# Moving the first FFN's last hidden splits from VectorE to GpSimd, and reordering quantising pieces, a weight subtraction and normalisations

### What does this kernel compute?

```python
x = x + _L0_attn_ref(_layernorm(x), Wq, Wk, Wv, Wo)      # 16 heads, full softmax, rope
x = x + _L0_ffn_ref(_layernorm(x), w1, w2, w3)           # first FFN, d 256, h 704
x = x + _L1_attn_ref(_layernorm(x), wq, wk, wv, wo)      # 32 heads, window, rope
x = x + _L1_ffn_ref(_layernorm(x), w1, b1, w2, b2)       # second FFN, h 1024

def _L0_ffn_ref(x, w1, w2, w3):
    x1 = _bitlinear(x, w1)               # x @ quantize(w1).T
    x2 = _bitlinear(x, w2)
    hidden = jax.nn.sigmoid(x1) * x2
    return _bitlinear(hidden, w3)
```

### What does the change do?

The six splits of group 1 move from VectorE to GpSimd, where they stand between `rotate(3)` and `rotate(4)`. `ternary(3)` goes ahead of the normalisation of tile 0, `ternary(4)` behind the last `move_low`, and `ternary(5)` follows it there, from its place among the hidden values of group 1. `weight_low(3)` waits for the normalisations of tiles 0 and 2 ahead of the second attention. A new helper, `ln_made`, makes GpSimd wait until VectorE has scaled a tile; it is called in three places. `minus_max(0)` goes ahead of `ln_pow(2, 1)`.

```diff
--- before.py
+++ after.py
@@ -358,6 +358,10 @@
             src, dst = (xk[:, t, :], xkn[:, t, :]) if use == 0 else (x[0:rows, t, :], xn[0:rows, t, :])
             dve.tensor_scalar(dst, src, mv[0:rows, i, 0:1], rstd[0:rows, i:i + 1], ALU.subtract, ALU.mult).then_inc(xn_ready, 1)
 
+        def ln_made(e, use, t):
+
+            e.wait_ge(xn_ready, ln_index(use, t) + 1)
+
         def ln_turn(e, use, t, dst):
 
             rows = P if use == 0 else ROWS[t]
@@ -457,7 +461,7 @@
 
         def split_hidden(e, layer, g, f):
 
-            engine = pool if (layer, g) == (0, 0) else dve
+            engine = pool if layer == 0 else dve
             a, b = columns(layer, g)
             n = up_index(layer, g, f)
             size = FC0[f] if layer == 0 else P
@@ -1687,14 +1691,15 @@
             empty(48)
             ternary(2)
             after_down0(0)
+            ternary(3)
             ln_norm(e, 2, 0)
             after_down0(1)
-            ternary(3)
             move_low(0)
             ln_norm(e, 2, 2)
-            ternary(4)
             empty(50)
             move_low(2)
+            ternary(4)
+            ternary(5)
 
             rope(0)
             empty(51)
@@ -1709,13 +1714,8 @@
             rope(4)
             hidden(1, 2)
             hidden(1, 3)
-            for n in range(4):
-                split_hidden(e, 0, 1, n)
             hidden(1, 4)
-            ternary(5)
             hidden(1, 5)
-            split_hidden(e, 0, 1, 4)
-            split_hidden(e, 0, 1, 5)
             turn_max(0)
             after_down0(2)
             rope(5)
@@ -1850,20 +1850,25 @@
             ln_pow(e, 1, 2)
             for n in range(6):
                 split_hidden(e, 0, 0, n)
-            weight_low(e, 3)
             ln_pow(e, 2, 0)
             ln_pow(e, 2, 2)
+            ln_made(e, 2, 2)
+            weight_low(e, 3)
 
             rotate(0)
             weight_low(e, 4)
             rotate(1)
             ln_pow(e, 1, 1)
+            ln_made(e, 1, 1)
             rotate(2)
             weight_low(e, 5)
             rotate(3)
+            for n in range(6):
+                split_hidden(e, 0, 1, n)
             rotate(4)
+            minus_max(e, pool, 0)
             ln_pow(e, 2, 1)
-            minus_max(e, pool, 0)
+            ln_made(e, 2, 1)
             rotate(5)
             minus_max(e, pool, 1)
             normalise(e, pool, 0)
```

### What does the profiler show before the change?

One profiled execution on the slowest core, in us unless ns is written; L12 is line 12 of the kernel. 1 busy time (PEld: TensorE's weight loads), 2 busy tenths in 40 slices (PEclk: granted clock), 3 DMA queues, 4 the chain that ended last, 5 costly groups with the idle time before them and its releaser, 6 DMA issues.

```text
span 195.0 us, 4499 instructions; the slowest of 8 cores (192.4 to 195.0 us)
## 1 busy us (share of the span) xinstructions
PE 172.9 (89%) x1678; PEld 104.5 (54%) x1678; DVE 158.7 (81%) x352; ACT 102.2 (52%) x236; POOL 106.2 (54%) x105
## 2 busy tenths in 40 slices
PE   7179697899999999999999899979799987999974
PEld 2046573344545444345655455755445766888663
DVE  6475979986978777569788878799999999886894
ACT  2024789878898876277574723422405321435451
POOL 5152812059999999970555338822656774613110
PEclk9966999999999999999999999999999999999999
DMA  3839999999100000000000000220000230000001
GB/s 108 213 88 246 285 326 264 353 298 307 34 3 0 5 0 3 0 0 3 0 3 0 2 3 0 45 52 16 17 0 0 45 55 0 3 0 3 0 0 54
DMA packets 13684, 13.83 MB, mean 71 GB/s; under 512 B 5632, under 2 KB 12000, under 8 KB 13408
## 3 DMA queue, kind: packets, MB, share of 16 engines
q1 hardware_dynamic: 12960, 13.03, 23.4%
q10 hardware_dynamic: 704, 0.52, 1.3%
HBM read 12.24 MB, written 0.26 MB: 64 GB/s over the span
## 4 chain that ended last, share of the span: by engine, by line
DVE 31%; POOL 28%; PE 16%; issue 8%; ACT 1%; POOLq 0%; DVEq 0%; ACTq 0%
POOL work L1815 6%; POOL t L1813 6%; POOL t L1817 5%; PE psum L788 4%; DVE mneg L1422 2%; DVE mneg L1493 2%; DVE area L1572 2%; POOL rstd L350 2%; DVE area L1570 2%; DVE less L1609 2%; PE psum L755 2%; PE psum L939 2%; POOL area L1822 2%; PE psum L723 2%; DVE area L1592 2%
## 5 line engine op out<-in xcount | busy, mean ns | idle before, releaser
L1219 ACT ACTIVATE area<-psum 128x320 f32<-128x320 f32 (+1 forms) x96 | 42.2, 496 | 14.1 <-PE psum L710 12.8
L1493 DVE TENSOR_REDUCE mneg<-psum 128x1 f16<-128x1024 f32 x31 | 37.1, 1221 | 9.5 <-PE psum L670 9.4
L710 PE MATMUL psum<-area 128*128 128x320 f16 (+1 forms) x96 | 27.9, 330 | 0.7 <-ACT area L1219 0.4
L723 PE MATMUL psum<-area 128*32 128x160 f32 (+1 forms) x512 | 22.3, 292 | 0.3 <-DVE thr L1435 0.3
L670 PE MATMUL psum<-area 128*128 128x512 f16 x62 | 18.5, 381 | 0.2 <-DVE mneg L1422 0.2
L1830 POOL TENSOR_TENSOR area<-area 128x512 f32<-128x512 f32 (+1 forms) x11 | 14.1, 1283 | 7.1 <-DVE area L1550 7.0
L723 PEld LDWEIGHTS psum<-area 128*32 128x32 f32 x512 | 12.7, 109 | 9.6 <-issue 5.9
L710 PEld LDWEIGHTS psum<-area 128*128 128x128 f16 x96 | 8.9, 97 | 15.8 <-ACT area L1219 8.4
L1813 POOL TENSOR_SCALAR t<-area,thr 128x1408 f16<-128x1408 f32 (+2 forms) x4 | 12.1, 3032 | 9.6 <-DVE thr L1435 9.5
L348 POOL TENSOR_SCALAR rstd<-mv 128x1 f32<-128x1 f32 (+2 forms) x12 | 2.8, 234 | 24.6 <-DVE mv L341 24.6
L904 PE MATMUL psum<-wo_s,area 128*128 128x256 f32 x64 | 15.1, 381 | 0.2 <-ACT area L1264 0.2
(11 more groups left out here) (142 smaller groups left out, 411.8 us busy)
## 6 DMA issues: line engine op xcount, KB each, us to landing
area<-f1w SPq DMA_DIRECT2D x2, 1024.0 KB, 15.0
wq_s<-wq SPq DMA_DIRECT2D x1, 2048.0 KB, 12.3
wo_s<-wo SPq DMA_DIRECT2D x1, 2048.0 KB, 16.8
area<-w SPq DMA_DIRECT2D x2, 704.0 KB, 7.9
area<-x_in SPq DMA_DIRECT2D x4, 256.0 KB, 7.6
area<-vals SPq DMA_DIRECT2D x32, 32.0 KB, 1.9
area<-w SPq DMA_DIRECT2D x1, 640.0 KB, 10.7
wk_s<-wk SPq DMA_DIRECT2D x1, 512.0 KB, 8.5
```

Source lines behind the costliest of these rows:

```text
L710: MM(bank(score_bank(step, part))[:, 0:heads * group_size(step)], KT[:, j, kt * P:(kt + 1) * P], q, start=True, stop=True).then_inc(st_rea ...
L723: last = MM(psum[QD * h:QD * h + QD, 7, 0:n], V0[:, kt, GJ[r][1], :], prob0[:, step % PR, h * n:(h + 1) * n], start=(kt == 0), stop=(kt == ...
L1219: act.activation(prob0[:, step % PR, part * n:(part + 1) * n], bank(score_bank(step, part))[:, 0:n], ACT.Exp, scale=float(D0) ** -0.5).the ...
L1493: dve.tensor_reduce(mneg[:, which:which + 1], psum[:, b:b + 2, :], AX.XY, ALU.max, negate=True).then_inc(max_done, 1)
```

### What were the times without the change?

| | before |
|---|---|
| time, median of 3 runs | 196.72 us |
| time, range | 196.61 to 213.55 us |
| the profiled execution's own time | 196.84 us |
| its span on the slowest core (core 2) | 195.0 us |
| spans of the 8 cores | 192.4 to 195.0 us |
| TensorE busy | 172.9 us (89%) |
| VectorE busy | 158.7 us (81%) |
| ScalarE busy | 102.2 us (52%) |
| GpSimd busy | 106.2 us (54%) |
| chain that ended last, by engine | DVE 31%, POOL 28%, PE 16%, issue 8% |

### Faster or slower?

The kernel now needs 1.3% less time.

| | before | after |
|---|---|---|
| time, median of the executions compared | 196.72 us (3 of 4) | 194.11 us (4) |
| ratio, 95% interval | | 0.987 (0.985 to 0.989) |
| slowest span | 195.0 us | 191.8 us |
| TensorE, VectorE, GpSimd busy | 172.9, 158.7, 106.2 us | 173.4, 154.2, 110.1 us |
| from GpSimd's cast of the sixth split of group 0 to the start of VectorE's last instruction | 90.93 to 90.97 us | 88.35 to 88.40 us |

The last line holds for all eight cores of each profiled execution. It begins where the change begins to act, so it leaves out how early or late a core got its data, which differs by up to 2.6 us between cores. In some executions, one of the four before (213.55 us) among them, a few cores ran at a lower TensorE clock throughout, and comparisons leave those executions or those cores out.

The account below looks back on a forecast made before the run. TensorE and VectorE limit in turn from 102 to 138 us; TensorE's three waits, 3.5 us, bound the gain. 3.2 us won less 0.3 us for new collisions: 196.7 - 2.9 = 193.8 us, within 192.2 to 195.8 us.

Parts of the forecast that it names:

- The last wait: TensorE's 1.35 us wait for the normalised tile 1; should go as VectorE loses about 4 us of splits and one piece.
- The collision at ternary(2): ternary(2)'s comparison took 2.13 us beside GpSimd's weight subtraction, 0.48 us without; held back, VectorE reaches the residual up to 1.65 us sooner.
- The first term: TensorE's 1.12 us wait for the normalised tile 0 should go, with ternary(3) filling the wait for the power.
- The two quantising pieces ahead of the first rope: They fall into about 3 us of VectorE's idle time from 113 to 126 us, so they cost little.
- The second wait: TensorE's 1.05 us wait for the last hidden value should go; GpSimd, idle 7 us, does a split in about 0.8 us.
- the rival: Splits and rotation on GpSimd (4.9 + 1.3 us) come late; second attention starts 1 us later, 197.7 us; no separate chance given.
- The carry to the end: From 138 to 172 us VectorE and TensorE both start earlier, nothing grows; nearly all of 3.2 us reaches the end.

### Why was the prediction right, and where its sum was off?

**What was said, and what came.** The prediction was 193.8 us, 2.9 us won. TensorE's three waits for VectorE (1.12, 1.05 and 1.35 us, 3.5 us together) would close while the rest of the kernel moved forward unchanged; it counted 3.2 us of them and took off 0.3 us. The kernel went from 196.72 to 194.11 us, ratio 0.987 (0.985 to 0.989). On every core the stretch from the start of the change to the last instruction fell from 90.95 to 88.37 us: 2.58 us.

**The main cause** is that TensorE no longer stands still for VectorE between the end of the first FFN's group 0 and the second attention. All its waits there, a small one of 0.19 us included, made 3.71 us before and 0.90 us after. It reaches the last of the places, the transposition of tile 1 ahead of the second attention, 2.69 us sooner, and 2.58 us of that reach the end. VectorE's busy time fell by 4.5 us. Not all of that is won, because TensorE's own order is now the limit from 106 to 132 us, but for one turn: VectorE itself waits 0.78 us for TensorE ahead of the second attention's first row maximum.

**No part does it alone.** The six splits moved alone won 1.46 us; put back on VectorE in the changed kernel they cost only 0.38 us, so everything else together wins 2.20 us. Of that, the weight subtraction held back alone won 0.22 us and ternary(5) moved alone 0.07 us. The wait of 1.05 us ahead of the last down product shows the overlap: it is gone with the splits moved alone, and it is also gone with everything but the splits, so once one is done the other has nothing left to win there. The moves of ternary(3) and ternary(4), of `minus_max(0)` and of GpSimd's other two waits for a scaled tile were not run by themselves.

**The last wait had a second cause, which the prediction does not name.** The prediction closed the wait of 1.35 us by taking work from VectorE ahead of it. But in the kernel before, the normalisation of tile 1 that TensorE waits for took 0.95 us, with GpSimd's first `minus_max` beside it (timelines of GpSimd and VectorE, core 2; it took 0.95 or 0.96 us on all eight cores):

```profile
136.19 1.05 POOL L484 TENSOR_TENSOR area<-area 128x512 f32<-128x512 f32 x1
...
136.44 0.95 DVE L359 TENSOR_SCALAR xn<-x,mv,rstd 128x256 f32<-128x256 f32 x1
```

In the changed kernel `minus_max(0)` stands ahead of the power and GpSimd's next rotation waits for the scaled tile, and the same normalisation takes 0.41 us. With the splits moved alone it still takes 0.96 us, and the wait is 0.96 us; with everything but the splits it takes 0.40 us, and the wait is 0.72 us. So up to 0.54 us of the 1.15 us by which this wait shrank belongs to the order on GpSimd. That is read from the traces; no run changed this order alone.

**The collision at ternary(2): mechanism right.** The prediction said that its comparison took 2.13 us only because GpSimd subtracted weights beside it. With the subtraction held back it takes 0.48 us; with it put back into the changed kernel, 2.13 us again, and 0.90 us are lost on the three cores that kept TensorE's granted clock at 1.00 (the other five fell to 0.50 after a wait of 1.73 us, and lost 2.4 us). The Trainium skill, "SBUF — State Buffer", section "SBUF: two separate sides", says that VectorE and GpSimd share one pair of ports as an exclusive lock: of a GpSimd operation and a VectorE operation in a two-port mode, or with two inputs in SBUF, whichever starts first has the pair for its whole length, and the other is blocked. This case's traces agree: the comparison, begun second, ended 0.28 us after the subtraction did (104.74 against 104.46 us), and an operation with two SBUF inputs took 2.51 instead of 0.75 us beside the same subtraction. No run shows in which mode the comparison ran. The change does not avoid this wholly: the held-back subtraction meets the comparison of ternary(4), which takes 0.98 instead of about 0.48 us.

**The first term was too large.** The first wait was counted to go, with ternary(3) filling the time of the power at no cost. VectorE did come to the down product's residual 1.46 us sooner, of up to 1.65 us said, but TensorE came to tile 0 only 0.84 us sooner. ternary(3) beside the power stretched it from 0.59 to 1.07 us, and 0.29 us of waiting stayed. In the kernel before with the subtraction alone held back, where ternary(3) stands behind that normalisation, TensorE came to tile 0 1.29 us sooner, with no wait.

**The two quantising pieces ahead of the first rope were not free.** The prediction put them at little, because VectorE had about 3 us of idle time there, and VectorE did absorb them. But the first rope releases GpSimd's queue of rotations and a 2.13 us subtraction, and tile 1's power waits at its end: its statistics were ready at 118.03 us, GpSimd began the power at 118.96 us. TensorE waits 0.41 us for it. With ternary(5) between two hidden values instead, that wait is gone and the stretch is 87.97 us, 0.40 us shorter. At tile 1's second transposition it brings 0.27 us, about half of what lies between the 3.2 us counted by 138 us and the 2.69 us measured.

**The second wait, and the rival: right.** The down product's 1.05 us vanished. A split on GpSimd was taken at 0.8 us and takes 0.74 us. The rival, that the splits and the rotation behind them come late and start the second attention 1 us later, did not occur: the last split ends at 129.37 us and the rotation at 130.60 us, before the first row maximum asks for GpSimd at 131.01 us.

**The carry to the end: right.** 2.58 of 2.69 us arrive; VectorE is busy 32.1 of 34 us from 138 to 172 us, 32.3 us before.

### What carries over to other kernels?

Where two engines limit in turn, count the waits of one for the other, not the busy time moved; a part's worth then depends on which others are in, so test it both alone and left out. Look also at how long the operation behind a wait took: here the one behind the last wait took twice its usual time, and an order on a third engine set that. Before work is put into an engine's idle time, follow what it delays: here VectorE's idle time was free, but GpSimd's queue behind the rope was not. Holding an operation back from one collision needs a look at what it meets in its new place: alone the hold won 0.22 us, while in the changed kernel, where the piece that it ran into stands later, it is worth 0.90 us.

### What did the runs show of the hardware?

With the subtraction put back, eight cores with the same order of work and the same 1.73 us wait of TensorE parted in two: on five the granted clock fell to 0.50 (1.2 GHz) after the wait, for over 3 us, and cost 1.5 us, on three it stayed at 1.00. The kernel before has a wait of 1.12 us at that place and kept 1.00 on all eight cores. Such a wait can thus cost nearly its own length again, and on some cores only. Such a loss is seen in the clock of the windows behind the wait, not in the wait.
